# Gated attention and mixture of experts: the last batch ordered and routed by itself, its rows brought to the first expert by one-hot products, and products of zeros in TensorE's waits

**Trace summary.** How to read it: one execution, slowest core, us unless ns; L and a number is a source line. 1 busy time by engine, 2 the same in 40 slices (tenths; PEclk the granted TensorE clock), 3 DMA queues, 4 the chain that set the end, 5 groups by cost and what they waited for, 6 DMA issues and landing times.

```text
span 367.4 us, 8304 instructions
## 1 busy us (share of the span) xinstructions
PE 312.7 (85%) x2822; PEld 275.4 (75%) x2822; DVE 185.3 (50%) x908; ACT 172.9 (47%) x649; POOL 147.3 (40%) x177
## 2 busy tenths in 40 slices
PE   4878899999999999875430999999999999999980
PEld 3547567866687668764330999999999999999980
DVE  3798888999999899875220122221122221112210
ACT  2499999989999999771020111111111111111110
POOL 5579287566867376536012011111111111111111
PEclk9989999999999999888655699999999999999995
DMA  7800890098313031202206278889888888888300
GB/s 209 305 6 22 309 345 12 23 304 299 116 24 88 1 116 25 87 2 86 87 15 187 54 233 259 274 263 281 265 271 272 258 268 270 261 272 273 119 16 11
DMA packets 39254, 60.53 MB, mean 165 GB/s; under 512 B 3193, under 2 KB 27675, under 8 KB 39217
## 3 DMA queue, kind: packets, MB, share of 16 engines
q1 hardware_dynamic: 35856, 53.28, 46.3%
q0 software_dynamic: 2816, 6.25, 4.9%
q10 hardware_dynamic: 544, 0.52, 0.4%
HBM read 44.60 MB, written 14.19 MB: 160 GB/s over the span
## 4 chain that ended last, share of the span: by engine, by line
PE 55%; DVE 16%; ACT 12%; issue 9%; POOL 4%; DMA 3%; DVEq 0%; POOLq 0%; SPq 0%
PE bank L1328 20%; PE bank L1341 18%; ACT probs L555 9%; DVE probs L721 4%; POOL expert_queue L443 2%; PE bank L1055 2%; DVE rows L788 2%; PE bank L1118 2%; PE bank L1351 2%; PE bank L1105 2%; DVE probsT L740 2%; PE bank L1033 2%; PE bank L1311 1%; PE bank L1141 1%; PE bank L1086 1%
## 5 line engine op out<-in xcount | busy, mean ns | idle before, releaser
L555 ACT ACTIVATE probs<-probs,low 128x128 f32<-128x128 f32 x256 | 99.2, 402 | 1.9 <-DVE low L721 1.9
L651 ACT ACTIVATE w_raw<-bank 128x480 f32<-128x480 f32 (+1 forms) x48 | 25.3, 527 | 138.3 <-PE bank L1328 138.3
L491 POOL DMA_INDIRECT out_dram<-q_rows,place x32 | 29.2, 913 | 136.6 <-issue 109.6
L1328 PE MATMUL bank<-xdT,w 128*128 128x160 f32 x512 | 80.7, 308 | 0.7 <-DVE xdT L958 0.7
L430 POOL TENSOR_TENSOR probs<-probs,r_total 128x512 f32<-128x512 f32 x64 | 66.2, 1051 | 35.0 <-DVE r_total L730 34.9
L1328 PEld LDWEIGHTS bank<-xdT,w 128*128 128x128 f32 x512 | 74.2, 196 | 0.9 <-issue 0.9
L1341 PE MATMUL bank<-w_raw,w 128*128 128x160 f32 x512 | 72.2, 299 | 0.0
L1341 PEld LDWEIGHTS bank<-w_raw,w 128*128 128x128 f32 x512 | 70.4, 190 | 0.0
L721 DVE CUSTOM_DVE_ANT_0 probs<-bank,mask_now 128x128 f32<-128x128 f32 x256 | 57.5, 283 | 4.8 <-PE bank L1074 4.4
L555 ACT ACTIVATION_READ_ACCUMULATOR probs<-probs,low 128x1 f32 x256 | 51.7, 202 | 0.0
L964 DVE COPY yT<-bank 128x320 f32<-128x320 f32 x16 | 7.9, 492 | 77.5 <-PE bank L1341 77.5
(11 more groups left out here) (110 smaller groups left out, 384.3 us busy)
## 6 DMA issues: line engine op xcount, KB each, us to landing
w<-in_L_ffn_w_dram SPq DMA_DIRECT2D x32, 1024.0 KB, 5.8
expert_queue<-empty_row SPq DMA_DIRECT2D x1, 5140.0 KB, 17.8
q_rows<-expert_queue SPq DMA_DIRECT2D x16, 321.2 KB, 5.8
ctx_rows<-in_ctx_dram SPq DMA_DIRECT2D x4, 512.0 KB, 9.6
out_dram<-rows SPq DMA_DIRECT2D x4, 512.0 KB, 4.2
x_all<-in_x_dram SPq DMA_DIRECT2D x3, 512.0 KB, 7.1
v_shift<-v SPq DMA_DIRECT2D x12, 128.0 KB, 2.2
x_all<-in_x_dram SPq DMA_DIRECT2D x2, 256.0 KB, 3.7
```

The lines of the kernel that those rows point to most:

```text
L491: pool.indirect_dma_start(out=out_rows, out_offset=bass.IndirectOffsetOnAxis(ap=place[i][:, s:s + 1], axis=0), in_=q_rows[i][:, s, D:2 * D ...
L555: last = act.activation(probs[:, i % NP_, j], probs[:, i % NP_, j], ACT.Exp, scale=-1.0, bias=low[:, i % NP_, j:j + 1], accum_out=total[:, ...
L651: act.activation(hidden[:, ms[0]:ms[-1] + 1, :], ps_hidden[m][:, 0:n].rearrange("p (m c) -> p m c", c=CAP), ACT.Gelu_apprx_tanh).then_inc( ...
L1328: last = pe.matmul(ps_hidden[m][:, c * CAP:(c + 1) * CAP], w1_sb[i % 2][:, k, f * P:(f + 1) * P], xdT[i % 2][:, k], start=(k == 0), stop=( ...
```

**Starting point.**

- median of 3 runs: 371.69 us (371.28 to 371.98)
- the profiled execution: 369.12 us, span of the trace 367.4 us
- TensorE products busy: 312.7 us, 85% of the span
- VectorE, ScalarE, GpSimd busy: 185.3, 172.9, 147.3 us
- mean granted TensorE clock: 0.928 of full

**Computes.**

```python
# B=4 batches of 512 tokens, 256 wide; 16 heads in windows of 64; 16 experts
def _top1_router(gate_logits, capacity):
    probs = softmax(gate_logits)
    mask = one_hot(argmax(gate_logits), 16)
    ranks = cumsum(mask, axis=0) - 1          # over all 2048 tokens, in order
    mask = mask * (ranks < capacity)          # capacity 160
    rank1 = sum(mask * ranks, axis=-1)
    weight = mask * probs
    combine_weights = weight[:, :, None] * one_hot(rank1, capacity)[:, None, :]
    return combine_weights, combine_weights > 0

x = x + tanh(g_xattn) * local_attention(layernorm(x), ctx, ctx, mask, ...)   # look-back window, W_o, b_o

tokens = layernorm(x).reshape(-1, 256)
combine_weights, sec_mask = _top1_router(tokens @ gate_w.T, capacity)
dispatch = einsum('sec,sd->ecd', sec_mask, tokens)
h = gelu(einsum('ecd,edf->ecf', dispatch, w1))     # w1: 16 x 256 x 1024
expert_out = einsum('ecf,efd->ecd', h, w2)         # w2: 16 x 1024 x 256
x = x + tanh(g_ffn) * einsum('sec,ecd->sd', combine_weights, expert_out)
```

**Modification.** The four batches no longer share one loop: the last batch has its own order of instructions on TensorE, VectorE, ScalarE and GpSimd, and the routing of batch 2 falls late in it. The last batch is routed in two halves of two tiles. Its slot numbers also stay in SBUF as numbers, VectorE compares them with 0 to 159 (`at_slot`, one-hot columns of expert 0), and TensorE adds the products of rows and columns to the transposed queue rows of expert 0 in the same PSUM bank, where the queue holds batches 0 to 2 only. The last batch is still scattered, after that read of the queue; the second expert's rows, and the other columns of the first expert's, are read after that. The transpose of the second expert's rows stands between the two halves of the first expert's second product. At the start and in the tail of the last batch TensorE multiplies 128x128 by 128x512 tiles of bf16 zeros (`keep_warm`), into banks that later work overwrites. The diff, cut to its core (the orders of ScalarE and the first part of VectorE's and GpSimd's are left out, and the restriction of `choose`, `weights_of`, `rank_of`, `route` and `count` to the tiles of a half):

```diff
+        def tiles(n, m):
+            return range(2 * m, 2 * m + 2) if n == LAST else range(T)
+        def piece(n, m):
+            return n + m
...
+            sp.wait_ge(scattered[0], 16 * T * B // 2)
+            sp.wait_ge(scattered[1], 16 * T)
+            sp.dma_start(q_rows[0][:, :, 0:D], queue[0:CAP, 0:D].rearrange("(s p) c -> p s c", p=SR)
+                         ).then_inc(rows_in[0], 16)
             store_x1(LAST)
-            for part in scattered:
-                sp.wait_ge(part, 16 * T * B // 2)
-            for e in range(NQ):
+            sp.wait_ge(scattered[1], 16 * T * B // 2)
+            load_rows(1, 1)
+            sp.wait_ge(xdT_ready, 1)
+            for e in (0, 2, 3):
                 load_rows(e, e)
...
+            pool.memset(idle_rows[:], 0.0).then_inc(idle_ready, 1)
...
+                if n == LAST:
+                    pool.wait_ge(rows_in[0], 16)
...
+            norm(LAST, 11)
+            x1_rstd_of(LAST, 0)
+            norm(LAST, 12)
+            norm(LAST, 13)
+            norm(LAST, 14)
+            norm(LAST, 15)
             scatter(LAST - 1)
             x1_rstd_of(LAST, 1)
-            scatter(LAST)
+            scatter(LAST, 0)
+            scatter(LAST, 1)
...
+                if n == LAST:
+                    dve.scalar_tensor_tensor(slot_no[:, ts], slot_f[:, ts], float(E * CAP), past[:, ts], ALU.add, ALU.add
+                                             ).then_inc(slot_no_ready, 1)
+                    dve.wait_ge(slot_no_ready, m + 1)
+                    dve.tensor_copy(slot[n % 2][:, ts], slot_no[:, ts]).then_inc(slots_ready, 1)
+                    return
+                dve.scalar_tensor_tensor(slot[n % 2][:, ts], slot_f[:, ts], float(E * CAP), past[:, ts], ALU.add, ALU.add
                                          ).then_inc(slots_ready, 1)
+            def mark_slots(m):
+                dve.wait_ge(slot_no_ready, m + 1)
+                for t in tiles(LAST, m):
+                    dve.tensor_scalar(at_slot[:, t], slot_iota[:], slot_no[:, t:t + 1], None, ALU.is_equal
+                                      ).then_inc(at_slot_ready, 1)
...
+            take_probsT(LAST, 10)
+            x1_norm(LAST, 0)
+            choose(LAST - 1)
+            r_total_of(LAST, 15)
             take_probsT(LAST, 12)
             take_att(LAST, 2)
+            weights_of(LAST - 1)
             take_probsT(LAST, 14)
-            x1_norm(LAST, 0)
+            rank_of(LAST - 1)
             take_att(LAST, 3)
+            choose(LAST, 0)
             x1_of(LAST, 1)
             x1_stats(LAST, 1)
             x1_norm(LAST, 1)
-            choose(LAST)
-            weights_of(LAST)
-            rank_of(LAST)
+            rank_of(LAST, 0, step=3)
+            weights_of(LAST, 0, step=5)
+            mark_slots(0)
+            choose(LAST, 1)
+            rank_of(LAST, 1, step=3)
+            mark_slots(1)
+            weights_of(LAST, 1, step=5)
...
+            def keep_warm(ps, times):
+                for _ in range(times):
+                    pe.matmul(ps[:], idle_rows[:, 0:P], idle_rows[:], start=True, stop=True)
...
+            def queued_xdT():
+                pe.wait_ge(rows_in[0], 16)
+                pe.wait_ge(probsT_taken[0], B * UNITS // 2)
+                for k in range(KD):
+                    for s in range(2):
+                        pe.matmul(ps_xdT[:, k * CAP + s * SR:k * CAP + (s + 1) * SR], q_rows[0][:, s, k * P:(k + 1) * P],
+                                  ident[0:SR, 0:SR], start=(k == 0 and s == 0), stop=False, skip_group_check=True)
+            def dispatch(m):
+                for t in tiles(LAST, m):
+                    pe.wait_ge(at_slot_ready, t + 1)
+                    for k in range(KD):
+                        last = pe.matmul(ps_xdT[:, k * CAP:(k + 1) * CAP], rows[LAST % 2][:, t, k * P:(k + 1) * P],
+                                         at_slot[:, t], start=False, stop=(t == T - 1), skip_group_check=True)
+                if m == 1:
+                    last.then_inc(xdT_ready, 1)
...
+            pe.wait_ge(idle_ready, 1)
+            keep_warm(bank[3], 7)
             pe.wait_ge(consts_ready, 1)
             wT_of(0, bank[4])
+            keep_warm(bank[3], 2)
...
+            pe.wait_ge(k_taken, value(LAST, 2, 2))
+            attend(LAST - 1, 2)
+            scores(LAST, 1)
+            probsT_of(LAST - 1, 14)
+            probsT_of(LAST - 1, 15)
+            pe.wait_ge(q_taken, value(LAST, 2, 2))
+            v_of(LAST, 0, ps_misc)
+            attend(LAST - 1, 3)
+            probsT_of(LAST, 0)
+            probsT_of(LAST, 1)
+            scores(LAST, 2)
+            pe.wait_ge(att_taken, value(LAST - 1, CHUNKS, 4))
+            project(LAST - 1, 1)
+            probsT_of(LAST, 2)
+            probsT_of(LAST, 3)
+            pe.wait_ge(v_taken, value(LAST, 2, 1))
+            v_of(LAST, 1, ps_misc)
+            probsT_of(LAST, 4)
+            probsT_of(LAST, 5)
+            scores(LAST, 3)
+            probsT_of(LAST, 6)
+            pe.wait_ge(x1_ready, value(LAST - 1, 2, 2))
+            attend(LAST, 0)
+            probsT_of(LAST, 7)
+            probsT_of(LAST, 8)
+            pe.wait_ge(v_taken, value(LAST, 2, 2))
+            x1nT_of(LAST - 1, 0)
+            attend(LAST, 1)
+            probsT_of(LAST, 9)
+            pe.wait_ge(x1nT_taken, value(LAST - 1, 2, 1))
+            x1nT_of(LAST - 1, 1)
+            pe.wait_ge(att_taken, value(LAST, CHUNKS, 2))
+            project(LAST, 0)
+            probsT_of(LAST, 10)
+            probsT_of(LAST, 11)
+            pe.wait_ge(x1nT_taken, value(LAST - 1, 2, 2))
+            route(LAST - 1)
+            probsT_of(LAST, 12)
+            pe.wait_ge(x1_ready, value(LAST, 2, 1))
             attend(LAST, 2)
+            probsT_of(LAST, 13)
+            pe.wait_ge(logits_taken, LAST - 1 + 1)
+            x1nT_of(LAST, 0)
             probsT_of(LAST, 14)
             probsT_of(LAST, 15)
-            pe.wait_ge(x1_ready, value(LAST, 2, 1))
-            x1nT_of(LAST, 0)
-            pe.wait_ge(att_taken, value(LAST, CHUNKS, 3))
+            pe.wait_ge(scores_taken, B * UNITS)
+            keep_warm(ps_scores[3], 2)
+            pe.wait_ge(x1nT_taken, value(LAST, 2, 1))
+            count(LAST - 1)
             attend(LAST, 3)
-            pe.wait_ge(scores_taken, B * UNITS)
+            pe.wait_ge(counts_taken, LAST - 1 + 1)
+            route(LAST, 0)
             project(LAST, 1)
+            pe.wait_ge(logits_taken, LAST + 1)
+            count(LAST, 0)
+            keep_warm(ps_scores[3], 13)
             x1nT_of(LAST, 1)
-            route(LAST)
-            count(LAST)
-            def xdT_of(turn, i, first):
+            keep_warm(ps_scores[3], 2)
+            route(LAST, 1)
+            keep_warm(ps_scores[3], 5)
+            count(LAST, 1)
+            queued_xdT()
+            dispatch(0)
+            dispatch(1)
...
+                    if first and d == 1:
+                        xdT_of(0, 1)
...
-            pe.wait_ge(att_taken, B * CHUNKS)
-            for i in range(2):
-                pe.wait_ge(probsT_taken[i], B * UNITS // 2)
-            pe.wait_ge(slots_ready, B)
-            xdT_of(0, 0, True)
+            pe.wait_ge(x1_ready, 2 * B)
+            pe.wait_ge(logits_taken, B + 1)
+            pe.wait_ge(slots_ready, B + 1)
+            pe.wait_ge(probsT_taken[1], B * UNITS // 2)
```

More of the change, by code:

```diff
@@ L142, in flamingo_kernel @@
         r_expsum = sb("r_expsum", [P, T])
+        slot_no = sb("slot_no", [P, T])
+        slot_iota = sb("slot_iota", [P, CAP])
+        at_slot = sb("at_slot", [P, T, CAP])
         ranks = sb("ranks", [P, T, E])
@@ L230, in o_bank, with logits_bank, counts_bank @@
         def o_bank(n, m):
-            return ps_scores[0] if n == LAST and m == 1 else project_home[m]
-        def x1nT_bank(n, m):
[L234 to L240, removed]
+            if n == LAST:
+                return (ps_wide, ps_scores[0])[m]
+            if n == LAST - 1:
+                return (ps_misc, ps_wide)[m]
+            return project_home[m]
+        def x1nT_bank(n, m):
+            if n == LAST:
+                return (ps_misc, ps_scores[1])[m]
+            if n == LAST - 1:
+                return (ps_misc, ps_misc)[m]
+            return x1nT_home[m]
+        def logits_bank(n, m):
+            if n == LAST:
+                return (ps_misc, ps_scores[2])[m]
+            return ps_misc if n == LAST - 1 else route_home
+        def counts_bank(n, m):
+            if n == LAST:
+                return (ps_misc, ps_scores[3])[m]
+            return ps_misc if n == LAST - 1 else count_home
+        def tiles(n, m):
+            return range(2 * m, 2 * m + 2) if n == LAST else range(T)
+        def piece(n, m):
+            return n + m
         block = es.enter_context(nc.Block())
@@ L437, in scatter @@
                 pool.wait_ge(prefilled, 16)
-                pool.wait_ge(slots_ready, value(n, 1, 1))
-                pool.wait_ge(weights_ready, value(n, 2, 2))
```

(225 more changed lines are left out.)

118 lines of the change are left out of this document (54 added, 64 removed).

**Estimate beforehand.** Bound: one serial chain from last attention product to first expert, TensorE's clock 0.56 at its end. Second expert 16 us earlier, attention tail another 0 to 4, start zeros under 1 either way: 354 us, range 347 to 361.

**After the run.** The edit saved 5.3% of the run time.

The changed kernel takes 351.72 us (350.32 to 352.98), the kernel before 371.59 us in the same measurement: a ratio of 0.9469, 95% interval 0.9439 to 0.9500, 19.9 us less. The profiled execution took 352.72 us, its span is 350.6 us. The span of the profiled execution before was 367.4 us, and that execution was 2.5 us under its kernel's median, so the two traces account for 16.8 us of the 19.9.

The account below looks back on a forecast made before the run.

Parts of the forecast that it names:

- The trip through memory moves behind the first expert: Between last attention product and first expert: one-hot columns, eight products and a copy, 2 to 2.5 us in place of 12.8.
- The second expert starts at about A + 24: At the second expert's start: after a stall of about 2.5 us it begins at about A + 24, 16 us earlier.
- The parts of that sum: Up to the second expert: first expert at A + 13, its 24 products 3.3 us, half its second product 2.2 us.
- the stall for the second expert's rows: Inside the first expert's second product: rows asked for at A + 18.5, come at about A + 21, about 2.5 us wait.
- The second expert's rows come at about A + 21: After the queue read at about A + 11: only then may the last batch's rows be scattered, so they come about A + 21.
- A + 11 and 7.5 and 3.7 us: Queue before the first expert: batch 2's scatters and read take about 7.5 + 3.7 us from A, there at about A + 11.
- The clock is held up by the zeros: Last projection and routing: with clock held up and halves, projection about 1.8 us, router products from 3.24 to about 0.8.
- The attention tail ends 0 to 4 us earlier: Last batch's attention tail: freed of batch 2's routing in its middle, it should end another 0 to 4 us earlier.
- Zeros at the start cost or give under 1 us: Kernel start: the products of zeros there were said to cost or give under 1 us.
- the strongest way to be slower: Tail and expert inputs: zeros miss the clock and delay ready work, batch 2's late scatters stall both: 374 us; slower 0.03.

**Why the prediction was right.**

The forecast was 354 us, 347 to 361; measured were 351.72 us, where the kernel before took 371.59. The forecast was right in its main mechanism, wrong in what it said of the clock, and lucky in one term of its sum. **The main cause of the gain, and its largest single part, is that the first expert no longer waits until the last batch's rows have been scattered and read back: with only that put back the kernel took 360.85 us, 9.1 more.** About as much together come from the last batch's own order and its routing in halves: with the rows through memory and no zeros in the tail, the kernel still took only 361.35 us, 9.3 less than before, and 364.39 when the last batch was also routed whole. As a ladder of medians: before 371.0; own order (with the zeros at the start) 364.4; halves 361.35; one-hot rows 353.24; zeros in the tail 351.72. The steps are 6.6, 3.0, 8.1 and 1.5 us. The two small ones rest on intervals that overlap, and on traces that give, from the start of the last output projection to the second expert, 3.5 us for the halves and 2.4 for the zeros.

Point by point, with A the start of the last output projection:

- *The trip through memory moves behind the first expert.* Right. The last scatter takes 2.93 us to land and the read of the rows 3.65, where they took 2.68 and 3.70 before, but the first expert runs meanwhile. The Trainium skill (DMA: Bandwidth & Descriptors, section "Anatomy of one DMA — SWDGE (gpsimd) path") puts a fixed cost of about 2.0 us on a transfer that GpSimd issues, most of it the confirmation that the last byte has landed. The traces agree as far as they go: the last scatter took 2.67 to 2.93 us in the five whose chain shows it.
- *The second expert starts at about A + 24, 16 us earlier than the A + 40.1 before.* Measured A + 24.1, in part by luck, as the next two points show.
- *The parts of that sum.* Two were put too small, and a wait took up the difference. The first expert was put at A + 13 and came at A + 14.2: from the last slot numbers to its first product passed 2.9 us (185.41 to 188.33), estimated at 2 to 2.5 from no row, and the last router products took 1.1 us, not 0.8. Its first product was taken as 24 instructions, the length of one row of the chain, but has 32; the other eight stand behind a transpose. It took 4.58 us, not 3.3. Both delays fell into the stall for the second expert's rows, which was foreseen as 2.5 us and was 0.43.
- *The second expert's rows come at about A + 21, because the last batch may be scattered only after the queue has been read.* The number was right (195.5, A + 21.4), the reason was not, and the forecast's own terms, A + 11 and 7.5 and 3.7 us, add to A + 22.2. That wait held only the first half's scatters, to 184.15 us. The second half's slots were written at 185.6 and its weights after them, its first scatter ran at 187.61; with the early read and the one-hot columns taken out the same scatter ran at A + 13.1 in place of A + 13.5. What bounds these rows is the routing of the second half.
- *The clock is held up by the zeros, and so the projection takes 1.8 us and the router products 0.8.* This is the step that failed. The projection took 1.99 us with the zeros and 1.99 without them; only for the router products did it hold, 1.06 us with the zeros and 1.89 without. The projection took 1.97 to 1.99 us in every program with the own order, against 3.53 before. With the order alone (rows through memory, the last batch routed whole, no zeros in the tail) the granted clock is 1.00 from 160 to 180 us, where it was 0.83 and 0.66 before; the others dip between 160 and 170 us, to 0.66 at the lowest, but are at full clock again by the projection. The order leaves a shorter tail for about as much of TensorE's work: in the changed kernel the attention's last exponential on ScalarE ends at 165.7 us and the projection starts 8.4 us later, before it ended at 162.3 and the projection started 12.6 us later, with 97 products between, two of them zeros, and 92 before. That this is what keeps the clock up is argued from the traces; no run varied it by itself. The zeros pay only after the projection, in the waits for VectorE and GpSimd: they take the stretch of 180 to 190 us from a clock of 0.63 to 1.00, and 2.4 us off the tail. And they are worth that only because the way to the first expert runs over TensorE: beside the way through memory they gave 0.5 us, within the spread of the runs, for during the wait of 10.4 us behind them the clock fell to 0.50 all the same. The Trainium skill (TensorE: Matmul & The Clock Gate, Part 1, "What's actually happening") says that "the default state is throttled, and activity releases the throttle"; these traces agree, with 0.50 in that wait and 1.00 in the stretch with the zeros.
- *The attention tail ends 0 to 4 us earlier.* In the traces A moved by 0.8 us, 1.5 to 3.0 in the experiments. As the price of the own order that was too little: of the 4.0 us that its trace gains up to the second expert, 2.4 lie behind A, where the projection takes 1.6 us less and the transposes and the router products 0.9.
- *Zeros at the start cost or give under 1 us.* Right as far as can be told: 351.34 us without them, and their 1.0 us at the start of that trace is no more than the programs with these zeros differ by near 95 us (95.41 to 96.73 for the same score products, 96.44 without).

Of the strongest way to be slower, zeros that fail to hold the clock and late scatters of batch 2 that stall the experts, little came: batch 2's scatters held the last batch's variance step on GpSimd from 178.06 to 178.75, 0.7 us.

**What to carry to other kernels.**

When a chain goes through memory between two stages, look for the first consumer that could be fed from what lies in SBUF already, and let its work hide the trip for the rest; then the trip's length counts only as far as it is longer than that work. Order the last pass of a pipeline by itself, since the work of the next pass that filled its gaps is missing. Products of zeros held the clock over these short waits (1.00 against 0.63), and paid only where the chain behind the wait ran over TensorE; at the last projection the own order had it at full with no zeros in the tail at all.

**What the runs showed that was not expected.**

In the middle of the attention, where TensorE's order is the same in both, the changed kernel lost time. The timelines of TensorE and VectorE at 95 to 98 us, the kernel before first and then the kernel after:

```profile
95.59 1.17 PE L1074 MATMUL bank<-kT,q_par 32*128 32x128 f32 x32
...
95.73 0.48 DVE L752 TENSOR_SCALAR attT<-bank,parity_mask 128x256 f32<-128x256 f32 x1 [0.32 <-PE bank L1105]
```

```profile
95.41 0.50 PE L1255 MATMUL bank<-kT,q_par 32*128 32x128 f32 x7
96.11 0.35 PE L1255 MATMUL bank<-kT,q_par 32*128 32x128 f32 x1 [0.20 <-issue]
96.81 0.52 PE L1255 MATMUL bank<-kT,q_par 32*128 32x128 f32 x4 [0.34 <-issue]
97.57 0.96 PE L1255 MATMUL bank<-kT,q_par 32*128 32x128 f32 x20 [0.25 <-issue]
...
97.76 0.48 DVE L840 TENSOR_SCALAR attT<-bank,parity_mask 128x256 f32<-128x256 f32 x1 [2.53 <-remote]
```

A run of 32 score products breaks into four with no wait for data that the profile shows, and VectorE stands for 2.53 us, while the scatters of batch 0 are under way. Both happen at the same place in the traces of the changed kernel and of all five experiments (VectorE stands for 2.50 to 2.55 us), and not in the kernel before. In the trace of the kernel after the granted clock then falls:

```profile
100.00:102.00 2.00, 2.00 (x6) 1.55 (x5) 2.00 (x18) 2.00 (x10) 1.92 (x2) 0.50 0.00 0
```

From the start of the broken run to the next run of score products pass 9.5 us there, where they were 7.0 in the kernel before. With the order alone the clock falls in the same way, and it is 9.5 us too; in the other four traces it stays at 1.00, and it is 7.8 us. So the broken run costs about 0.8 us, and the fall of the clock, in two of the six traces, another 1.7. The profiled execution of the changed kernel, 352.72 us, is one of its two longer ones (350.32, 350.71, 352.72 and 352.98 us); that the fall divides them is likely, not shown. It is as large as the ladder's step of 1.5 us for the zeros and more than half of that for the halves, so the two traces' values behind the start of the last projection, 2.4 and 3.5 us, say more about these steps. What breaks the run is open: no run tried it.
